# Packing query and key channels into three 128-row pieces, and streaming the turned probabilities past column tiles of values

**Trace summary.** One profiled execution on the slowest core, in us unless ns is written; L12 is line 12 of the kernel. 1 busy time (PEld: TensorE's weight loads), 2 busy tenths in 40 slices (PEclk: granted clock), 3 DMA queues, 4 the chain that ended last, 5 costly groups with the idle time before them and its releaser, 6 DMA issues.

```text
span 1492.4 us, 42939 instructions
## 1 busy us (share of the span) xinstructions
PE 1176.0 (79%) x18861; PEld 917.0 (61%) x18880; DVE 759.9 (51%) x2007; ACT 470.3 (32%) x1022; POOL 238.9 (16%) x248
## 2 busy tenths in 40 slices
PE   5999999997999999763799931848888989874251
PEld 2666665664777777662577721737788888763131
DVE  2333333334455544343344435615676677665786
ACT  1333333332444443132344410422232233223040
POOL 3200000052200000007000036045321333000000
PEclk8999999997999998555899975958697789755565
DMA  9000000213100000013111111000000000000001
GB/s 336 15 21 23 23 23 23 70 49 95 50 2 2 2 2 2 1 51 120 51 49 54 49 54 50 1 2 4 4 4 4 4 4 4 3 2 1 0 1 42
DMA packets 28790, 48.36 MB, mean 32 GB/s; under 512 B 3632, under 2 KB 21696, under 8 KB 28352
## 3 DMA queue, kind: packets, MB, share of 16 engines
q1 hardware_dynamic: 25536, 39.33, 8.6%
q0 software_dynamic: 3072, 6.30, 1.3%
HBM read 33.20 MB, written 12.41 MB: 31 GB/s over the span
## 4 chain that ended last, share of the span: by engine, by line
PE 64%; DVE 15%; POOL 11%; ACT 6%; issue 3%; DMA 1%; POOLq 0%; ACTq 0%; DVEq 0%
PE ps L727 8%; PE ps L1150 6%; PE ps L1027 4%; PE ps L854 4%; PE ps L1052 4%; PE ps L915 3%; PE ps L792 3%; POOL big L666 3%; POOL big L670 3%; PE ps L733 3%; PE ps L900 3%; PE ps L878 2%; POOL rows_dram L645 2%; PE ps L747 2%; PE ps L1198 2%
## 5 line engine op out<-in xcount | busy, mean ns | idle before, releaser
L1150 PE MATMUL ps<-big 128*128 128x32 bf16 x7680 | 218.3, 181 | 52.4 <-DVE big L1968 26.1
L1150 PEld LDWEIGHTS ps<-big 128*128 128x128 bf16 x7680 | 208.1, 99 | 63.8 <-DVE big L1968 30.6
L727 PE MATMUL ps<-big,consts 128*96 128x512 f32 x256 | 128.5, 628 | 13.7 <-DVE consts L1567 13.7
L1956 DVE TENSOR_REDUCE big<-ps 128x24 f32<-128x48 f32 x160 | 32.8, 205 | 119.9 <-PE ps L1150 119.3
L666 POOL TENSOR_SCALAR_AFFINE_SELECT big<-big 128x1536 f32<-128x1536 f32 (+1 forms) x32 | 48.7, 1547 | 225.9 <-ACT big L1508 225.9
L1714 DVE TENSOR_REDUCE big<-ps 128x12 bf16<-128x1536 f32 x32 | 56.2, 1757 | 47.8 <-PE ps L878 47.8
L727 PEld LDWEIGHTS ps<-big,consts 128*96 128x96 f32 x256 | 37.9, 167 | 65.6 <-issue 57.6
L1508 ACT ACTIVATE big<-ps,neg_reg 128x1536 bf16<-128x1536 f32 (+1 forms) x32 | 47.5, 1536 | 95.9 <-PE ps L1135 95.9
L1403 ACT ACTIVATE big<-ps 128x512 f32<-128x512 f32 x96 | 50.4, 598 | 84.6 <-PE ps L900 84.6
L1346 ACT ACTIVATE big<-ps 128x512 f32<-128x512 f32 x96 | 50.4, 598 | 73.4 <-PE ps L775 73.4
L1583 DVE TENSOR_REDUCE big<-ps 96x128 f32<-96x512 f32 x32 | 22.0, 687 | 97.7 <-PE ps L727 96.6
(11 more groups left out here) (366 smaller groups left out, 2343.3 us busy)
## 6 DMA issues: line engine op xcount, KB each, us to landing
big<-x_dram SPq DMA_DIRECT2D x16, 384.0 KB, 3.3
consts<-packed_dram SPq DMA_DIRECT2D x1, 4459.0 KB, 17.6
rows_dram<-big SPq DMA_DIRECT2D x1, 3744.0 KB, 17.9
big<-rows_dram SPq DMA_DIRECT2D x39, 96.0 KB, 2.0
results_dram<-big SPq DMA_DIRECT2D x39, 96.0 KB, 1.6
big<-w_dram SPq DMA_DIRECT2D x12, 288.0 KB, 3.6
big<-w_dram SPq DMA_DIRECT2D x16, 192.0 KB, 4.0
big<-w_dram SPq DMA_DIRECT2D x4, 576.0 KB, 5.8
```

What stands on the lines that cost most here:

```text
L727: last = nc.tensor.matmul(o[0:HC, :], w[:, c, at:at + HC], xT[:, c, :], start=(c == 0), stop=(c == 1))
L1150: last = nc.tensor.matmul(sums_wide(g, k), kernel_part(i, part)[:, at:at + P], x, start=(part == 0), stop=(part == 1), skip_group_check=True)
```

**Starting point.**

- median of 3 executions: 1489.28 us (1476.92 to 1492.47)
- profiled execution, its own time: 1494.14 us
- span of the trace: 1492.4 us
- TensorE matmul busy, whole span: 1176.0 us (79%)
- VectorE, ScalarE, GpSimd busy: 759.9 (51%), 470.3 (32%), 238.9 (16%) us
- pooled stage, 48 to 340 us: TensorE busy, granted clock: 286.38 of 292 us, 0.98
- full-attention stages, 372 to 560 us: TensorE busy, granted clock: 186.66 of 188 us, 1.00
- value product, mean of a pass (128x64 weights, 17 columns): 211 ns

**Reference program.**

```python
# 12 heads of 16 channels, C = 192
# stage "tok": x [16, 512, 192]; two windows of 256 tokens each
q, k, v = split(x @ w_qkv.T + b_qkv)
q = q.reshape(..., 4, 64, 16).max(axis=3)       # each 4 queries pooled by maximum: 128 rows per image
h = softmax(q * 16 ** -0.5 @ k.T) @ v           # per head and window: 64 x 256
h = h @ w_proj.T + b_proj                       # [16, 128, 192]
# stages "at" and "ff": full attention over the 128 tokens of an image
h = h + proj(softmax(q @ k.T * 16 ** -0.5) @ v)          # q, k, v from LN(h)
x = LN(h); x = x + proj(softmax(q @ k.T * 16 ** -0.5) @ v)   # q, k, v from LN(x) * g + b
# then: an expert layer (top 2 of 8), a Sinkhorn attention, a quantized MLP
```

**Modification.** Queries and keys of the three attention stages are made in three products of 128 rows instead of four of 96: the weights are loaded in an order in which the first piece holds 128 query channels, the second 128 key channels and the third 64 of each. Copies bring the parts to the places where scores read them; in the pooled stage VectorE makes one of the key copies. In the value product the values (16 columns and 16 columns of ones, 32 in all) are the stationary operand in one of four column tiles and the turned probabilities stream: 128 columns a pass in full attention, 64 in the pooled stage. The result comes out transposed, 32 rows per head. VectorE turns it in blocks of 32x32, takes the reciprocal of the sums, multiplies and turns it back; TensorE's two turns and ScalarE's copy of the result go. The projection sums three chunks of 128 rows, whose weights are loaded head by head with rows of zeros between. In full attention the copy of values moves from VectorE to ScalarE and is made four units ahead, and the products of later units are placed otherwise. The other stages are unchanged.

```diff
+        def home(co, r):
+
+            return co, slice(32 * r, 32 * r + 32)
+
+        def head_at(v):
+
+            return v if v < HEADS // 2 else HEADS // 2 + (v - HEADS // 2 + 2) % (HEADS // 2)
+
+        MAIN, SIDE, SIDE_TO, LAST = slice(0, HC), slice(HC, P), slice(64, HC), slice(0, 64)
+
+        QKV_ORDER = ((0, 0, C), (C, C + P, C - P), (2 * P, C, P), (2 * C, 2 * C, C))
+
+        def qk_weights(w, c, j):
+
+            at = (0, 2 * P, P)[j]
+            return w[:, c, at:at + P]
+
+        def out_tile(v):
+
+            return ps[1][32 * (v % 4):32 * (v % 4) + 32, 3, v // 4 * P:(v // 4 + 1) * P]
+
+        def spread(name):
+            at, _, cols = OFFSET[name]
+            return consts[:, at:at + GROUPS * C]
...
                 o, xT, w = tk_bank(n, j), tk_x[n % 2], f_weights("tok_w")
-                if j < 4:
-                    at = j % 2 * C + j // 2 * HC
+                if j < 3:
                     for c in range(2):
-                        last = nc.tensor.matmul(o[0:HC, :], w[:, c, at:at + HC], xT[:, c, :],
-                                                start=(c == 0), stop=(c == 1))
+                        last = nc.tensor.matmul(o, qk_weights(w, c, j), xT[:, c, :], start=(c == 0), stop=(c == 1))
...
-                    pe.wait_ge(sem("tk_onT"), n)
-                for r in range(GROUPS):
-                    pe.wait_ge(sem("tk_p"), GROUPS * u + r + 1)
-                    for par in range(2):
-                        h = HEADS // 2 * co + 2 * r + par
+                    pe.wait_ge(sem("tk_on"), n)
+                for banks in ((0, 1), (2,)):
+                    pe.wait_ge(sem("tk_p"), GROUPS * u + banks[-1] + 1)
+                    for w in range(WINDOWS):
                         for k in range(2):
-                            for w in range(WINDOWS):
-                                at = r * TB + (2 * w + k) * P + par * WQ
-                                last = nc.tensor.matmul(
-                                    ps[1][w * WQ:(w + 1) * WQ, 3, h * (HD + 1):(h + 1) * (HD + 1)],
-                                    f_pT[u % 2][:, at:at + WQ], tk_ve[n % 2][:, 2 * w + k, h, :],
-                                    start=(k == 0), stop=(k == 1), skip_group_check=True)
+                            for r in banks:
+                                for par in range(2):
+                                    v = HEADS // 2 * co + 2 * r + par
+                                    at = r * TB + (2 * w + k) * P + par * WQ
+                                    last = nc.tensor.matmul(
+                                        out_tile(v)[:, w * WQ:(w + 1) * WQ], tk_ve[n % 2][:, 2 * w + k, head_at(v), :],
+                                        f_pT[u % 2][:, at:at + WQ], start=(k == 0), stop=(k == 1),
+                                        skip_group_check=True)
                 last.then_inc(sem("tk_pv"), 1)
...
 
             def f_qk_piece(g):
 
-                block, part, co = g // 4, g % 4 // 2, g % 2
-                pe.wait_ge(sem("f_xT"), min(4 * block + 4 if g > 3 else 8, U))
-                if g > 4:
-                    pe.wait_ge(sem("f_v"), g)
+                block, j = g // 3, g % 3
+                if g < 3:
+                    pe.wait_ge(sem("f_xT"), 8)
+                else:
+                    pe.wait_ge(sem("f_xT"), 4 * block + 4)
+                    pe.wait_ge(sem("f_v"), 4 * block + j)
                 w = f_weights(f_stage(4 * block) + "_w")
                 for c in range(2):
-                    last = nc.tensor.matmul(f_qk_bank(g), w[:, c, part * C + co * HC:part * C + (co + 1) * HC],
-                                            f_xT[block % 2][:, c, :], start=(c == 0), stop=(c == 1))
+                    last = nc.tensor.matmul(f_qk_bank(g), qk_weights(w, c, j), f_xT[block % 2][:, c, :],
...
-                pe.wait_ge(sem("f_xT"), min(u + 9, U))
+                    pe.wait_ge(sem("f_on"), u)
                 for k in range(HEADS):
-                    h = f_head(k)
+                    v = f_head(k)
                     if k % 4 == 0:
                         pe.wait_ge(sem("f_p"), GROUPS * u + k // 4 + 1)
-                    for w in range(2):
-                        at = k * P + w * WQ
-                        last = nc.tensor.matmul(ps[1][w * WQ:(w + 1) * WQ, 3, h * (HD + 1):(h + 1) * (HD + 1)],
-                                                f_pT[u % 2][:, at:at + WQ], f_ve[u % 8][:, h, :],
-                                                start=True, stop=True)
+                    last = nc.tensor.matmul(out_tile(v), f_ve[u % (V_AHEAD + 1)][:, head_at(v), :],
+                                            f_pT[u % 2][:, k * P:(k + 1) * P],
+                                            start=True, stop=True, skip_group_check=True)
                 last.then_inc(sem("f_pv"), 1)
 
-            def f_turn_o(u):
+            def f_project(u):
                 pe.wait_ge(sem("f_on"), u + 1)
-                for c in range(2):
-                    last = nc.tensor.transpose(ps[1][0:HC, 3, c * P:(c + 1) * P], f_on[:, c * HC:(c + 1) * HC],
-                                               ident[:, :])
-                last.then_inc(sem("f_oturned"), 1)
-
-            def f_project(u):
-                pe.wait_ge(sem("f_onT"), u + 1)
                 pe.wait_ge(sem("f_p"), GROUPS * min(u + 2, U))
-                w = f_weights(f_stage(u) + "_pw")
-                for c in range(2):
-                    last = nc.tensor.matmul(ps[1][:, 0, 0:C], f_onT[:, c, :], w[:, c, :],
-                                            start=(c == 0), stop=(c == 1))
+                w = spread(f_stage(u) + "_pw")
+                for c in range(GROUPS):
+                    last = nc.tensor.matmul(ps[1][:, 0, 0:C], f_onT[:, c * P:(c + 1) * P], w[:, c * C:(c + 1) * C],
+                                            start=(c == 0), stop=(c == GROUPS - 1))
                 last.then_inc(sem("f_proj"), 1)
...
             for w in range(4):
                 f_v_product(w)
-            for g in range(4):
+            for g in range(3):
                 f_qk_piece(g)
             for u in range(-1, U + 1):
+                piece, ahead = f_piece_of(u), 0 <= u and u + V_AHEAD < U
                 if u + 1 < U:
                     f_scores(u + 1)
-                if u + 5 < U:
-                    f_qk_piece(u + 5)
+                if piece is not None:
+                    f_qk_piece(piece)
+                elif ahead:
+                    f_v_product(u + V_AHEAD)
                 if 0 < u:
                     f_project(u - 1)
                 if u + 1 < U:
                     f_turn_max(u + 1)
+                if u + 9 < U:
+                    f_turn_x(u + 9)
                 if 0 <= u < U:
                     f_pv(u)
                 if u + 1 < U:
                     f_turned_scores(u + 1)
-                if 0 <= u < U:
-                    f_turn_o(u)
-                if u + 5 < U:
-                    f_v_product(u + 5)
-                if u + 9 < U:
-                    f_turn_x(u + 9)
+                if piece is not None and ahead:
+                    f_v_product(u + V_AHEAD)
...
             def f_qk_out(g):
-                block, part, co = g // 4, g % 4 // 2, g % 2
+                block, j = g // 3, g % 3
                 act.wait_ge(sem("f_qk"), g + 1)
-                if part == 0:
+                for rows, to, c in ((MAIN, MAIN, 0), (SIDE, SIDE_TO, 1)) if j < 2 else ((LAST, LAST, 1),):
+                    if j == 1:
+                        last = nc.scalar.activation(f_k[block % 2][to, c, :], f_qk_bank(g)[rows], ACT.Copy)
+                        continue
                     for par, mask in enumerate((f_even, f_odd)):
-                        last = nc.scalar.activation(f_q[block % 2][par][:, co, :], f_qk_bank(g), ACT.Identity,
-                                                    bias=f_zero, scale=mask)
-                else:
-                    last = nc.scalar.activation(f_k[block % 2][:, co, :], f_qk_bank(g), ACT.Copy)
+                        last = nc.scalar.activation(f_q[block % 2][par][to, c, :], f_qk_bank(g)[rows], ACT.Identity,
+                                                    bias=f_zero[rows], scale=mask[rows])
+                if j == 2:
+                    last = nc.scalar.activation(f_k[block % 2][LAST, 1, :], f_qk_bank(g)[64:P], ACT.Copy)
                 last.then_inc(sem("f_qkT"), 1)
+
+            def f_take_v(w):
+                act.wait_ge(sem("f_vmade"), w + 1)
+                nc.scalar.activation(f_ve[w % (V_AHEAD + 1)][:, :, 0:HD], f_v_out(w).rearrange("p (h d) -> p h d", d=HD),
+                                     ACT.Copy).then_inc(sem("f_v"), 1)
...
                 f_qk_out(g)
             for u in range(-1, U + 1):
-                if 0 < u:
-                    f_o_out(u - 1)
-                if 0 <= u and u + 8 < U:
-                    f_x_out(u + 8)
+                piece, ahead = f_piece_of(u), 0 <= u and u + V_AHEAD < U
```

(164 more changed lines are left out.)

128 lines of the change are left out of this document (63 added, 65 removed).

**Estimate beforehand.** TensorE was taken as the bound in both attention stages: -43 (pieces) - 19 (value product) + 7 (projection, less the turn) + 13 (new waits) = -42 us, giving 1447 us, range 1422 to 1478.

**After the run.** The edit saved 4.0% of the run time.

The changed kernel takes 1426.97 us (median of 4, 1425.78 to 1430.18), the kernel before beside it 1490.05 us; the ratio is 0.9597 with a 95% interval of 0.9539 to 0.9656. It is faster by 4.0%; forecast were 1447 us, 2.8%.

A forecast was written before the change was run, and what follows sets the result against it.

The forecast's parts named there:

- one product less, pooled stage: Query and key pieces, pooled stage: three products instead of four save 1.8 us per image, 16 images, -29 us.
- one product less in full attention, with the new waits: Full attention: 1.8 us saved per block of four units, 8 blocks, -14 us, against 13 us of new waits.
- value product, turn and projection, full attention: Full attention: value product 0.9 instead of 1.5 us, -19 us; turn gone (0.17 us), third projection chunk added (0.3 us), +5 us.
- the same, pooled stage: Pooled stage: nothing counted for the value product; turn gone, third projection chunk added, 0.15 us more each, +2 us.
- the pooled stage keeps 48 passes and I count nothing there: Value product of the pooled stage: still 48 passes, so no saving was counted.
- The charge for new waits in full attention: Full attention: VectorE's longer dividing and ScalarE's added copies make TensorE wait 0.4 us more per unit, 13 us.
- The longer division on VectorE: Division of the value product's result: two block turns, about 0.55 us each, make it some 1.0 us longer.
- The rival: Value product: passes differing only in column tile do not overlap, 0.11 us each, 2.6 us per unit; 1523 us, slower 0.08.

**Why the prediction was right, and what it sized wrong.**

The change is faster because TensorE, which was busy for 98 to 99% of the attention stages, has less to do there: a query and key product of 1.8 us less per image, and value products in 1.02 and 0.80 us instead of 1.5. With four pieces put back alone the kernel took 1444.4 us, with the old value product put back alone 1456.1 us, against 1427 us with both; so the value product is the larger part (29 us) and the pieces the smaller (17 us). The direction and the cause were forecast; the gain was put at 42 us and came out at 63 us in the first comparison and at 53 us later, against the median of 23 executions of the kernel before on one chip (1480.3 us).

Term by term, each from steady periods, where both kernels had the full clock:

| term | forecast | measured |
|---|---|---|
| one product less, pooled stage | 16 x -1.8 = -29 us | 16 x -1.23 = -20 us |
| one product less in full attention, with the new waits | -14 + 13 = -1 us | 8 x -0.2 = -1.5 us |
| value product, turn and projection, full attention | -19 + 5 = -14 us | 32 x (7.41 - 7.86) = -14 us |
| the same, pooled stage | +2 us | 16 x (18.39 - 19.21) = -13 us |

The third line takes the unit of 7.86 us that the forecast took; most blocks of the kernel before also have one unit of 8.25 us, and by these it is -17 us. The last line holds with four pieces; with three, the new value product gives 0.43 us per image, 7 us. The parts therefore do not simply add up.

The step that failed was "the pooled stage keeps 48 passes and I count nothing there". The number of passes was taken as the price. Each pass loads 32 columns of weights instead of 64, and passes go round four column tiles; 48 of them take 1.02 us instead of 1.51. The opposite error is in the first line: the saved product counted in full, while in the pooled stage TensorE then waits 0.35 us per image for VectorE, which now copies a part of the keys, and 0.16 us for ScalarE's second key copy. The two errors, 15 us missed and 9 us too much, partly cancel; that the sum comes near the 49 us of the steady terms is in part luck.

The charge for new waits in full attention, 0.4 us per unit, was right in size and in place for the steady blocks. ScalarE needs four copies of 0.72 us for the first piece, and the copy of the turned maxima stands behind them. TensorE waits 1.24 us in that unit of a block and 0.39 us in another, behind the copies of the third piece, which is nearly the 1.8 us that the saved product gave. Without three of these copies the kernel took 1414.0 us, 13 us less, and a block of four units 28.15 us instead of 29.46. The longer division on VectorE, with block turns of 0.58 us where 0.55 had been estimated, holds nothing up in the steady state of full attention.

The charge left out the start of the stage. There TensorE waits 2.83 us for ScalarE's nine copies of the first block's pieces, where with four pieces put back it waits 0.68 us for six; behind the longer wait the granted clock is 1.2 GHz, and the first period takes 12.55 us, against 7.92 us with four pieces and 8.14 us without the three copies. So over full attention as a whole the three pieces are a loss: 265.6 and 262.5 us in two profiles of the changed kernel, 255.7 us with four pieces put back. All that the three pieces gain is gained in the pooled stage, which ends 21.8 us earlier than with four; 4.0 of these belong to the stall told below.

The rival, passes that differ only in their column tile do not overlap, was wrong twice. With passes of one tile put next to each other the value product took 1.53 us instead of 0.80, so the round of tiles does overlap them; and even then the kernel took 1453 us and not 1523, since a pass of 128 columns with 32 columns of weights costs 64 ns, while the estimate had taken 110 ns from the whole-array piece. The Trainium skill, TensorE: Matmul & The Clock Gate, section "Why this matters for your kernels", has three column tiles with passes of 512 columns at 2.38 times the speed. Here four tiles with 128 columns gained 1.9 times (64 to 33 ns), with 64 columns 1.8 times (38 to 21 ns). The Trainium skill, TensorEngine Tiling (Array Packing), section "Performance Considerations", proposes to swap the stationary and the streaming operand where the streamed one has 32 columns, with four column tiles. That is this change, where the streamed values had 17 columns, and the runs agree: with the old value product put back the kernel took 29 us more.

Two more things were not in the forecast, both of the kernel before. The first is a single stall: in its pooled stage, a chain of small VectorE operations (the reciprocal roots of eight images) held up one row maximum, TensorE waited 2.4 us and the granted clock fell to 1.2 GHz for 3.4 us; that image took 23.21 us instead of 19.21. This is the row of the kernel before:

```profile
242.28 0.26 PE L755 MATMUL ps<-identb,big 128*96 128x128 bf16 x1 [2.41 <-DVE big L1593]
```

In the changed kernel VectorE pools once in each unit instead of twice in every second one, and the image takes 17.16 us like all others; with four pieces and VectorE's old order the stall is back (22.41 us instead of 18.39). The second is the clock in the last units of full attention. In both profiles of the kernel before it fell from 2.4 to 1.2 GHz some 40 us before the stage's end, after TensorE had been busy with waits of about 1 us at most, and the last four periods took 37.6 and 37.5 us. The changed kernel had the full clock there and took 21.1 us. With the old value product put back, the same four periods took 26.3 us almost wholly at the full clock, so about 11 of the 16.5 us between the two kernels are the clock. Why it fell in the kernel before and not in the changed one, whose TensorE is idle for more of these units, stays open.

The steady terms (49 us), the stall (4) and the clock (11), less the 4.5 us lost in the first period of full attention, make about 59 of the 67.6 us between the two profiled spans. Of the rest, 4.4 us lie behind full attention, in stages that the change leaves alone. Whether these parts account for the spread between executions is not shown.

**What to carry to other kernels.**

Where one engine is busy for 99% of a stage, price each group of its instructions from start to start and count pass by pass what a new shape does to it, in every stage it touches: an unchanged number of passes does not mean an unchanged cost. Then ask which copies the new shape needs and whose queue they stand in; here three small copies in front of a copy on the critical path cost 13 us, nearly all of the 14 us (8 times 1.8) that the saved product could give in that stage. Look at the start of the stage too, where all copies come at once: there the new pieces cost more than they gave later. And look for the single long period among equal ones, since a stall of 2.4 us can cost 4 us when the clock falls with it.

**What the runs showed of the hardware.**

- An fp32 pass with 128 rows, 32 columns of weights and 128 streamed columns costs 64 ns if its neighbours go to the same column tile and 33 ns if they go round four tiles; with 64 streamed columns 38 and 21 ns (the grouped order in one execution). A whole-array pass of 512 columns takes 0.45 us.
- A block turn of 128x384 fp32 on VectorE takes 0.58 us, from PSUM and from SBUF alike; a copy of this size from PSUM 0.56 us.
- The same kernel on the same chip took 1471.4 to 1491.4 us, with a mean granted clock from 0.843 to 0.820.
